# Decay exponents of a chunked scan from two 16-bit halves, and the state's part scaled by another engine

**Trace summary.** One profiled execution on the slowest core, in us unless ns is written; L12 is line 12 of the kernel. 1 busy time (PEld: TensorE's weight loads), 2 busy tenths in 40 slices (PEclk: granted clock), 3 DMA queues, 4 the chain that ended last, 5 costly groups with the idle time before them and its releaser, 6 DMA issues. The chain is left out here.

```text
span 965.6 us, 21938 instructions
## 1 busy us (share of the span) xinstructions
PE 843.1 (87%) x6334; PEld 627.7 (65%) x6334; DVE 749.5 (78%) x1778; ACT 622.1 (64%) x1547; POOL 348.9 (36%) x323
## 2 busy tenths in 40 slices
PE   2559999995599998899997899996599999899998
PEld 1438777774267776767776466663267777767776
DVE  5747777765888886678887499998878887668886
ACT  3757676672867776766665545442767776766775
POOL 2038888884300000401111599895300000401111
PEclk9569999998699999999999799998699999989999
DMA  5011111110000000000000000000000000000000
GB/s 144 1 33 34 34 33 49 33 33 17 1 1 1 0 0 1 1 1 1 0 0 0 1 1 0 0 0 0 0 1 1 0 0 1 2 10 19 19 18 24
DMA packets 18790, 12.42 MB, mean 13 GB/s; under 512 B 3460, under 2 KB 18232, under 8 KB 18744
## 3 DMA queue, kind: packets, MB, share of 16 engines
q1 hardware_dynamic: 16040, 9.23, 3.4%
q0 software_dynamic: 544, 2.10, 0.7%
q10 hardware_dynamic: 2160, 0.53, 0.3%
HBM read 9.76 MB, written 2.10 MB: 12 GB/s over the span
## 5 line engine op out<-in xcount | busy, mean ns | idle before, releaser
L615 ACT CAST moe_disp_eh<-moe_disp_T 128x512 f16<-128x512 f32 x128 | 72.2, 590 | 62.8 <-PE moe_disp_T L478 62.6
L968 ACT CAST moe_comb_eh<-moe_comb_T 128x512 f16<-128x512 f32 x128 | 68.7, 589 | 65.2 <-PE moe_comb_T L886 65.2
L556 DVE TENSOR_TENSOR moe_disp_el<-moe_disp_T,moe_disp_eh 128x512 f16<-128x512 f32 x128 | 85.4, 688 | 30.9 <-ACT moe_disp_eh L615 28.4
L948 POOL TENSOR_TENSOR x_res<-x_res,moe_comb_part 128x128 f32 (+1 forms) x64 | 29.2, 456 | 212.5 <-DVE x_res L931 212.5
L909 DVE TENSOR_REDUCE moe_comb_nmx<-moe_comb_L 128x1 f32<-128x1024 f32 x64 | 78.3, 1224 | 34.5 <-PE moe_comb_L L876 34.5
L659 POOL TENSOR_TENSOR moe_sT<-moe_disp_aff,moe_sT 128x128 f32 x32 | 13.7, 427 | 237.8 <-ACT moe_sT L623 237.8
L489 PE MATMUL moe_disp_S<-moe_xh,moe_disp_eh 128*128 128x256 f16 x512 | 94.8, 273 | 0.2
L895 PE MATMUL moe_comb_O<-moe_eo,moe_comb_eh 128*128 128x256 f16 x512 | 91.1, 273 | 0.0
L492 PE MATMUL moe_disp_S<-moe_xh,moe_disp_el 128*128 128x128 f16 x512 | 89.7, 219 | 0.0
L608 ACT ACTIVATE moe_disp_e<-moe_disp_L,moe_disp_nmx 128x512 f32<-128x512 f32 x128 | 88.8, 701 | 0.0
L897 PE MATMUL moe_comb_O<-moe_eo,moe_comb_el 128*128 128x128 f16 x512 | 87.8, 219 | 0.0
(11 more groups left out here) (295 smaller groups left out, 2436.1 us busy)
## 6 DMA issues: line engine op xcount, KB each, us to landing
x_res<-in_x_dram POOLq DMA_DIRECT2D x2, 1024.0 KB, 11.7
ssm_ew<-in_Wg SPq DMA_DIRECT2D x16, 128.0 KB, 2.0
ssm_ew<-in_Wu SPq DMA_DIRECT2D x16, 128.0 KB, 2.2
ssm_ew<-in_Wd SPq DMA_DIRECT2D x16, 128.0 KB, 2.1
out<-x_res SPq DMA_DIRECT2D x32, 64.0 KB, 1.5
se_nat<-in_slot_embeds ACTq DMA_DIRECT2D x1, 512.0 KB, 5.8
wp_nat<-in_in_proj_w SPq DMA_DIRECT2D x1, 384.0 KB
wout_nat<-in_out_proj_w SPq DMA_DIRECT2D x1, 128.0 KB
```

Of the source, the lines that this page charges most:

```text
L556: nc.vector.tensor_tensor(el[:, g, :, :], TB[g % 2][:, :, :], eh[:, g, :, :], ALU.subtract)\
L615: nc.scalar.copy(eh[:, g, :, :], TB[g % 2][:, :, :]).then_inc(hi_ready, 1)
```

**Starting point.**

| what | value |
|---|---|
| median of 3 runs | 967.3 us (966.98 to 968.11) |
| the profiled execution, and its span | 967.35 us, 965.6 us |
| busy over the span: PE, DVE, ACT, POOL | 87%, 78%, 64%, 36% |
| granted TensorE clock in the scan's slices from 72 us on | 0.9 or more |
| masked product `pr` on GpSimd, starts of two in a row | 149.32 and 159.76 us: a period of 10.44 us |
| GpSimd: `pr`, then gate `gt` | 2.37 and 1.27 us |
| TensorE: output projection L1293 | 1.16 us |
| VectorE: residual, six taps, z gate, x gate, sum `y`, causal `gm` | 0.43, 2.71, 0.68, 0.69, 0.68, 0.41 us |
| VectorE: `gm` starts, ends | 159.21, 159.62 us |
| ScalarE: 512-column pass `bc` starts, the next, `zt`, starts | 152.96, 153.44 us |
| TensorE, 16-bit matmul of 256 columns (L489), of 128 (L492) | 273, 219 ns |

**Computes.**

```python
dt = softplus(dt_raw + dt_bias)
dA = exp(-exp(A_log) * dt)
dtx = dt[..., None] * xh                       # xh = silu(conv(x_ssm))
def step(h, inp):
    dA_t, dtx_t, B_t, C_t = inp
    h = h * dA_t[:, :, None, None] + dtx_t[..., None] * B_t[:, :, None, :]
    y_t = einsum('bhpn,bhn->bhp', h, C_t)
    return (h, y_t)
y = (ys + D[:, None] * xh) * silu(z)
return residual + y @ out_proj_w.T
```

**Modification.** The exponents' table `a` is kept also as a 16-bit high half `ah` and a remainder `al`. GpSimd makes the product with the mask from `ah` into a 16-bit tile; ScalarE makes that of `al`, eight activations of 128 columns between its two tanh, once TensorE is done with the tile before. TensorE multiplies both by a 16-bit copy of the mask `after`, added up in PSUM. The scaling of the state's part goes from ScalarE (eight activations of 64 columns) to VectorE (one instruction of 512 columns, after the weighted x).

```diff
@@ ssm_inputs
+            dve.wait_ge(a_ready, 1)
+            chain(dve, dve_step, nc.vector.tensor_copy(ah[:, :, :], a[:, :, :]), 8)
+            nc.vector.tensor_tensor(al[:, :, :], a[:, :, :], ah[:, :, :], ALU.subtract)
...
             rows.on_scalar(act)
+            nc.scalar.copy(c.after16[:, :], c.after[:, :])
@@ ssm_scan, TensorE, decay
                 pe.wait_ge(am_ready, k + 1)
                 wait(pe, dd_ready, k)
+                pe.wait_ge(am_low, k + 1)
                 for b in range(BATCH):
-                    last = nc.tensor.matmul(DB[b][:, :, :], c.after[:, :], am[:, b, :, :], start=True, stop=True)
+                    nc.tensor.matmul(DB[b][:, :, :], c.after16[:, :], amh[:, b, :, :], start=True, stop=False)
+                    last = nc.tensor.matmul(DB[b][:, :, :], c.after16[:, :], aml[:, b, :, :], start=False, stop=True)
                 last.then_inc(decay_done, 1)
@@ ScalarE
-            def state_part(r, q):
-
-                k, pp = at(r, q)
-                act.wait_ge(from_state_done, k + 1)
-                wait(act, y_ready, k)
+            def low_decays(r, q):
+
+                k, pp = at(r, q)
+                wait(act, decay_done, k)
                 for b in range(BATCH):
                     for h in range(NH):
-                        col = b * CH + h * HD
-                        last = nc.scalar.activation(yo[:, b, h, :], GB[:, col:col + HD], ACT.Copy,
-                                                    scale=ecum[:, bass.ds(b * TILES + k, 1), h])
-                last.then_inc(yo_ready, 1)
+                        last = nc.scalar.activation(aml[:, b, h, :], c.upto[:, :], ACT.Copy,
+                                                    scale=al[:, bass.ds(b * TILES + k, 1), h])
+                last.then_inc(am_low, 1)
...
-            periods(act, ((x_copy, 1), (first_tap, 1), (bc_copy, 1), (z_tanh, 1), (state_part, 0), (x_tanh, 1),
+            periods(act, ((x_copy, 1), (first_tap, 1), (bc_copy, 1), (z_tanh, 1), (low_decays, 2), (x_tanh, 1),
                           (decay_exp, 1), (b_copy, 1), (high_weights, 1)), K)
@@ GpSimd, decays
-                each = of_tile(a, k).unsqueeze(3).broadcast_to([P, BATCH, NH, P])
+                each = of_tile(ah, k).unsqueeze(3).broadcast_to([P, BATCH, NH, P])
                 upto = c.upto[:, :].unsqueeze(1).unsqueeze(1).broadcast_to([P, BATCH, NH, P])
-                nc.gpsimd.tensor_tensor(am[:, :, :, :], upto, each, ALU.mult).then_inc(am_ready, 1)
+                nc.gpsimd.tensor_tensor(amh[:, :, :, :], upto, each, ALU.mult).then_inc(am_ready, 1)
@@ VectorE
+            def state_part(r, q):
+                k, pp = at(r, q)
+                dve.wait_ge(from_state_done, k + 1)
+                nc.vector.tensor_tensor(yo[:, :, :, :], GB[:, :].rearrange("p (b h e) -> p b h e", b=BATCH, h=NH),
+                                        of_tile(ecum, k).unsqueeze(3).broadcast_to([P, BATCH, NH, HD]), ALU.mult)\
+                    .then_inc(yo_ready, 1)
...
-            periods(dve, ((weighted_x, 0), (residual, -1), (taps, 1), (z_gate, 1), (x_gate, 1), (add_up, 0),
+            periods(dve, ((weighted_x, 0), (state_part, 0), (residual, -1), (taps, 1), (z_gate, 1), (x_gate, 1), (add_up, 0),
                           (causal, 1), (update, 0), (skip, 0), (stats, -1)), K)
```

More of the change, by code:

```diff
@@ L1007, in moe, with ssm_inputs @@
         moe_combine(nc, c, f"{name}_comb", xT, eo, store)
-def ssm_inputs(nc, c, name, xT, dt_half, a, ecum, etot):
+def ssm_inputs(nc, c, name, xT, dt_half, a, ah, al, ecum, etot):
     with ExitStack() as ctx:
@@ L1143, in _, with ssm_scan @@
             nc.scalar.activation(etot[:, :, :].rearrange("p t h -> p (t h)"), CU[:, P:2 * P], ACT.Exp)
-def ssm_scan(nc, c, name, xT, dt_half, a, ecum, etot):
+def ssm_scan(nc, c, name, xT, dt_half, a, ah, al, ecum, etot):
     with ExitStack() as ctx:
@@ L1161, in ssm_scan @@
         xg = sb("xg", [P, 2, 2, BATCH, P])
-        am, dd = sb("am", [P, BATCH, NH, P]), sb("dd", [P, BATCH, NH, P])
+        dd = sb("dd", [P, BATCH, NH, P])
+        amh, aml = (ctx.enter_context(nc.sbuf_tensor(f"{name}_{w}", [P, BATCH, NH, P], F16)) for w in ("amh", "aml"))
         gm, pr = sb("gm", [P, BATCH, P]), sb("pr", [P, BATCH, NH, P])
@@ L1187, in ssm_scan @@
         gd_ready, gt_ready = sem("gd_ready"), sem("gt_ready")
-        am_ready, pr_ready = sem("am_ready"), sem("pr_ready")
+        am_ready, am_low, pr_ready = sem("am_ready"), sem("am_low"), sem("pr_ready")
         zeroed, from_state_done = sem("zeroed"), sem("from_state_done")
@@ L1548, in ssm @@
         xT = sb("xT", [P, 2, BATCH * SEQ], F16)
-        tables = [sb(n, [P, NT, NH]) for n in ("dt_half", "a", "ecum", "etot")]
+        tables = [sb(n, [P, NT, NH], dt) for n, dt in (("dt_half", F32), ("a", F32), ("ah", F16), ("al", F32),
+                                                       ("ecum", F32), ("etot", F32))]
         ssm_inputs(nc, c, "ssm_in", xT, *tables)
@@ L1848, in build @@
         c.upto, c.after = sb("upto", [P, P]), sb("after", [P, P])
+        c.after16 = sb("after16", [P, P], F16)
         c.st = sb("st", [P, NT, 6])
```

**Forecast.** The prediction took a closed VectorE-GpSimd ring, durations adding to about 10.4 us, to bound the scan's 10.44 us period. With the period unchanged and perhaps 0.3 us lost once in the fill, it gave 968.0 us, range 965.5 to 974.0.

**After the run.** The kernel needs nearly the same time, 0.24% more.

The changed kernel takes 969.65 us (median of 14 runs, 966.97 to 970.76) against 966.95 us of the kernel before (14 runs). The ratio is 1.0024, 95% interval 1.0016 to 1.0033: slower by 0.24%, which is 2.3 us (the two medians are 2.7 us apart).

A forecast was written before the change was run, and what follows sets the result against it.

The forecast's parts named there:

- the likelier case: Whole kernel: time within 0.2% of the one before, chance 0.55; likeliest time 968.0 us.
- The ring sets the period, and work off it buys nothing.: Scan: closed VectorE-GpSimd ring of about 10.4 us sets the 10.44 us period; 0.8 us freed on TensorE is worth nothing.
- The change touches nothing in the ring.: Scan period: no instruction in the ring changes, so the period stays 10.44 us.
- The state's part is free on VectorE.: VectorE before the residual: one added 128x512 multiply from PSUM, 0.69 us, fits into 1.82 us of idle time.
- ScalarE is the tight place, with 0.2 us of slack.: ScalarE before the tanh: eight passes at 0.26 us, 155.05 to about 157.15, tanh at 157.37; the period stays.
- The way to slower: ScalarE's scalings from SBUF: 0.39 us each, tanh 0.8 us late in about 15 periods, about 979 us.
- The scan's start (its fill) longer by 0.3 us, once: Scan's fill: may lose 0.3 us once, the second tile's low half standing ahead of the first tanh.

The follow-up runs named there:

- the second set of runs: The changed kernel itself measured once more, nothing altered, against the kernel before: 970.02 us (8 runs), ratio 1.0034 (1.0022 to 1.0045).

**Why the prediction came out as it did.**

The prediction gave 968.0 us, with 965.5 to 974.0 as its range. It had the scan's period unchanged, gave 0.55 to a time within 0.2% of the one before and 0.32 to slower by over 0.2%. The median of the runs was 969.65 us, and the kernel 0.24% slower: inside the range, but the period did grow, and the likelier case didn't come. That the miss stayed small is in part luck: the passes overran their estimate by 0.35 us, and 0.2 us of that fell into time that was free.

The main cause of the slowdown that was shown is that ScalarE's eight passes for the low half (`aml`), which wait for the decay matmuls of the tile before, end 0.1 us too late for the tanh behind them. The scan's period is a ring of GpSimd (masked product, gate), TensorE (output projection), VectorE (residual, taps), ScalarE's tanh and VectorE again (gates, sum, mask). After the change the tanh starts at 159.87 us in a period whose taps end at 159.74, 4.51 us after the output projection started at 155.36; before it was 4.40 us (152.97 to 157.37). The 14 periods from the second masked product to the last took 145.48 us before and 146.79 us after, 1.31 us more, and 146.76 us in a second trace of the changed kernel. With a second tile for the low half, so that ScalarE needn't wait for those decay matmuls, and all else as changed, they took 145.50 us and the kernel 0.9999 of the time before (0.9985 to 1.0013).

Point by point:

- **The ring sets the period, and work off it buys nothing.** Right. TensorE's decay step fell from 1.88 to 1.03 us (1.05 was forecast), and with the low half made only once, so that ScalarE was free as well, the 14 periods took 145.50 us: the same as before.
- **The change touches nothing in the ring.** Wrong. The prediction counted the tanh only as a bound on ScalarE's slack. But in the kernel before the x gate of VectorE started at 158.00 us, 0.03 us after the tanh ended at 157.97, so whatever starts the tanh later makes the period longer: the x gate started 0.75 us after the z gate before and 0.83 us after the change, and the period went from 10.44 to 10.52 us.
- **The state's part is free on VectorE.** Right. It took 0.69 us, as forecast, out of 1.82 us of idle time. With this move alone the 14 periods took 145.52 us.
- **ScalarE is the tight place, with 0.2 us of slack.** Right place, wrong sign: this is the term that was mis-sized. The prediction had each of the eight passes at 0.26 us, 2.1 us in all, the first one 0.05 us behind the decay step, and the last one done 0.2 us before the tanh. The passes measured 0.294 us each ((159.87 - 157.52) / 8), 0.27 us more for eight, and the first began 0.14 us after the last decay matmul, 0.09 us more. Together about 0.35 us, which eats the 0.2 us and leaves the tanh 0.1 us late or a little more. The 0.09 us go by the profile's modelled end of a matmul and are the less certain part. The 0.26 came from rows of passes that read PSUM and write 32 bits (64 columns at 0.20 us, and the time per column of a 512-column one), while the new ones read SBUF and write 16 bits; which of the two makes the difference wasn't tried.
- **The way to slower, passes at 0.39 us as in the input stage, the tanh 0.8 us late in each period, about 979 us.** It named the right mechanism with too high a price: those passes take scale and bias from memory, the new ones only a scale. The measured 0.294 us lay between. How steep the price is was shown with four more passes in the same place: 1.18 us more in each period, 987.39 us in all.
- **The scan's start (its fill) longer by 0.3 us, once, since the second tile's passes stand ahead of the first tanh.** Right: the time from the z tanh to that tanh was 2.82 us in both traces of the changed kernel against 2.45 us before, 0.37 us more. With two tiles for the low half it was 2.82 us as well, and 2.45 us in the kernels that make no low half there.

The Trainium skill bears on the mis-sized term. "ScalarE: Activation LUTs", in the section on what ACT_TABLE_LOAD costs, gives an activation with constant operands 186 ns and 0.833 ns per column, about 93 ns more for each operand read per partition, and an overlap of about 93 ns between passes in a row. For the 128 columns of the new passes and one such operand that is an estimate of 386 ns, and 293 ns from start to start. The trace agrees: 388 ns mean, 294 ns from start to start. By this estimate the eight passes take 2.34 us, and the slack would have come out at zero instead of 0.2 us.

The loss is not all placed. Of the 2.3 us (3.3 us in the second set of runs) the 14 steady periods hold 1.3. The fill, from the scan's first memset to its second masked product, was longer by 1.46 and 1.05 us in the two traces of the changed kernel, and the late tanh explains 0.37 us of that. But it was also longer by 0.70 us with two tiles for the low half and by 1.26 us with the low half made once, and neither kernel lost time in sum (ratios 0.9999 and 0.9993). From 60 to 75 us TensorE's granted clock fell to 0.5 in every trace but one, for unlike stretches: about 3.4 us in the kernel before, 6.8 us in the first trace of the changed one. The one trace without it is that with only the state's part moved; there the fill was 0.84 us shorter than before, and over 12 runs that kernel took 0.9983 of the time before (0.9970 to 0.9995). The end of the scan goes with the clock as well: the last output projection took 1.81 us before, at a mean granted clock of 0.60, and 1.16 us after the change, at 1.00. What of the rest is fixed and what is the clock stays open; that the removed wait takes back the whole loss within the interval is what the runs show.

**What to carry to other kernels.**

When work is moved off a busy engine, write down for each engine on the ring the time between when it is free and when the ring needs it, and price new instructions by rows of the same operand kinds and the same source memory: here 0.034 us per pass, times eight, and a first pass that began 0.09 us later turned 0.2 us of slack into a loss in every period. An instruction that waits for a buffer to come free can be on the ring although its own result is needed much later; a second buffer moved it off without touching any work. A step made 0.85 us shorter on an engine that the ring doesn't pass at that point was worth nothing here.

**What the runs showed of the hardware.**

The granted clock of a stretch and the pace of the matmuls in it disagreed in the first microseconds of the scan. The windows view of the kernel after (stretch, length, then busy us with instruction counts for PE, PEld, DVE, ACT and POOL, granted clock, share of DMA, GB/s) says 1.00 from 60 to 61 us:

```profile
60.00:61.00 1.00, 1.00 (x6) 0.56 (x4) 0.00 (x0) 0.29 (x1) 0.00 (x0) 1.00 0.10 30
```

while the timeline has the four decay matmuls 0.42 to 0.43 us apart, which were 0.21 to 0.22 us apart in a steady period:

```profile
60.46 0.63 PE L1231 MATMUL ssm_DB<-ssm_amh,after 128*128 128x512 f16 x1
60.89 0.63 PE L1232 MATMUL ssm_DB<-ssm_aml,after 128*128 128x512 f16 x1
61.32 0.58 PE L1231 MATMUL ssm_DB<-ssm_amh,after 128*128 128x512 f16 x1
61.74 0.38 PE L1232 MATMUL ssm_DB<-ssm_aml,after 128*128 128x512 f16 x1
```

That is the pace of the lower level, 1.2 GHz, so there the 16-bit decay step took 1.66 us (60.46 to 62.12), little less than the 1.88 us of the 32-bit one in the kernel before at the upper level. The same stretch of both kernels, before and then after, has seven of the same 256-column matmuls, 0.21 us apart in both, at a granted clock of 0.50 in the one and 1.00 in the other:

```profile
58.00:59.00 1.00, 1.00 (x7) 0.69 (x6) 0.00 (x0) 0.00 (x0) 0.27 (x1) 0.50 0.86 231
```

```profile
58.00:59.00 1.00, 1.00 (x7) 0.69 (x6) 0.00 (x0) 1.00 (x4) 0.46 (x1) 1.00 0.86 249
```

"TensorE: Matmul & The Clock Gate" of the Trainium skill warns, in its part "Seeing it yourself", that clock events in a trace can be unreliable; this trace agrees, and where the two disagreed here, the distance between like matmuls was the reading that the times of the kernel followed.
